# Two of the adds over each tile handed from VectorE to adding DMAs, and the second layer's weights prepared at other times

### What does this kernel compute?

```python
e = jnp.stack([tbl_f[ids[:, f]] for f in range(39)], axis=1)     # (512, 39, 16)
x0 = xk = e
for W in (f0, f1, f2):           # W: (fields of xk * 39, 128)
    z = jnp.einsum('bfd,bgd->bfgd', x0, xk).reshape(b, f * g, d)
    cur = jnp.einsum('bpd,pm->bmd', z, W)                        # (512, 128, 16)
    outs.append(cur); xk = cur
z = jnp.sum(jnp.concatenate(outs, axis=1), axis=-1)              # (512, 384)
h = jnp.concatenate([z, dense_ctx], axis=1)
h = relu(h @ W_top1 + b_top1); h = relu(h @ W_top2 + b_top2)
return h @ W_top3                                                # (512, 1)
```

### What does the change do?

For each tile, the add of the third and fourth group of `scaled` onto the first two (128x1024, L539) and the add of the fifth group's three fields (128x384, L547) are no longer VectorE's. GpSimd issues two adding DMAs within SBUF: the first in the tile's last slot, as soon as four groups are scaled; the second, onto the first group's place, in slot 1 of the next tile (`FOLD_AT`), when the first DMA has landed and the fifth group is scaled. A two-element add stands before each on GpSimd. VectorE adds the second group's place (slot 2) and the first's (slot 3) into `sums`, and does the last two steps in slot 4. At the start, the first piece of the second layer's weights is loaded ahead of the first layer's, and transposed, rounded and subtracted before the first embeddings; the second piece is transposed after the third of the first layer's seven matmuls, the last one after all of them, and the second batch of embeddings is split before the last piece.

```diff
@@ -36,7 +37,9 @@
 LAST_A = A_FIELDS[-1][1] - A_FIELDS[-1][0]
 MACS = 1 + 4 * (GROUPS - 1)
 
-TAIL = 5
+TAIL = 3
+
+FOLD_AT = 1
 
 
 W1_PIECES = [(0, 4), (4, 8), (8, 10)]
@@ -147,7 +150,7 @@
 
         scaled = sb("scaled", [128, 2, GROUPS, 4, MAPS])
         sums = sb("sums", [128, 2, 4, MAPS])
-        pace = sb("pace", [128, 1, FH], i32)
+        pace = sb("pace", [128, 2, FH], i32)
         x2t = sb("x2t", [128, 2, SUBS, MAPS])
         diag_sb = sb("diag_sb", [128, 2, SB, F0 + 1])
 
@@ -209,6 +212,10 @@
         a_group_done = sem("a_group_done")
         macs = sem("macs")
         scaled_ready = sem("scaled_ready")
+
+        halved = [sem("halved0"), sem("halved1")]
+        folded = [sem("folded0"), sem("folded1")]
+        paced = sem("paced")
         tail_step = sem("tail_step")
         x2t_ready = sem("x2t_ready")
 
@@ -236,15 +243,12 @@
 
             return not isinstance(t, int) or 0 <= 4 * t + k < CHUNKS
 
-        def slots(eng, one, first=None, second=None):
+        def slots(eng, one, first=None):
 
             one(0, -2)
             if first:
                 first()
-            one(0, -1)
-            if second:
-                second()
-            for k in range(PER_BT + 1):
+            for k in range(-1, PER_BT + 1):
                 one(0, k)
             with eng.Fori(1, B // BT - 1) as t:
                 for k in range(1, PER_BT + 1):
@@ -261,6 +265,10 @@
                 return t - 1, HALVES + h
             return None, None
 
+        def adds_of(t, k, s):
+
+            return 16 * SUBS // 2 * 4 * t + 16 * (SUBS // 2 * k + s // 2 + 1)
+
         def tile_of(t, k, s):
             return SUBS * 4 * t + SUBS * k + s
 
@@ -274,14 +282,19 @@
             sp.dma_start(sel_sb[:, 0:SEL_F], sel.bitcast(bf16)[:, 0:SEL_F]).then_inc(consts_in, 16)
             sp.dma_start(sel_sb[:, SEL_3:SEL_COLS], sel.bitcast(bf16)[:, SEL_3:SEL_COLS]).then_inc(consts_in, 16)
             sp.dma_start(eye_sb[:, :], eye_mask).then_inc(consts_in, 16)
+            def load_w1(p):
+                lo, hi = W1_PIECES[p]
+                sp.dma_start(s_sb[:, GG * lo:GG * hi, :], w1[:, GG * lo:GG * hi, :]).then_inc(w1_in[p], 16)
+
+            load_w1(0)
             sp.dma_start(w0_raw[:, 0, :, :], w0a).then_inc(w0_in, 16)
             sp.dma_start(w0_raw[:, 1, :, :], w0b).then_inc(w0_in, 16)
             sp.dma_start(ids_sb[:, :, :], ids).then_inc(ids_in, 16)
             sp.dma_start(table_rows_sb[:, :, :], table_rows).then_inc(ids_in, 16)
 
             sp.wait_ge(first_in[0], 16 * FQ)
-            for p, (lo, hi) in enumerate(W1_PIECES):
-                sp.dma_start(s_sb[:, GG * lo:GG * hi, :], w1[:, GG * lo:GG * hi, :]).then_inc(w1_in[p], 16)
+            load_w1(1)
+            load_w1(2)
             sp.wait_ge(first_in[1], 16 * FQ)
             sp.dma_start(w2_sb[:, :, :], w2).then_inc(late_in, 16)
             sp.dma_start(wt1_sb[:, :, :], wt1).then_inc(late_in, 16)
@@ -354,6 +367,35 @@
                     pool.indirect_dma_start(
                         out=e_sb[0:rows, i, :], out_offset=None, in_=tables,
                         in_offset=bass.IndirectOffsetOnAxis(ap=ids_now[0:rows, 0, i:i + 1], axis=0)).then_inc(e_in, 16)
+
+            def keep_pace(before):
+
+                if not isinstance(before, int) or before > 0:
+                    pool.wait_ge(paced, before)
+                nc.gpsimd.tensor_tensor(pace[0:1, 1:2, 0:2], table_rows_sb[0:1, :, 0:2], table_rows_sb[0:1, :, 0:2],
+                                        ALU.add).then_inc(paced, 1)
+
+            def sum_scaled(t, k, h):
+
+                s, i = h // GROUPS, h % GROUPS
+                if i == GROUPS - 1 and exists(t, k):
+
+                    pool.wait_ge(scaled_ready, HALVES * 4 * t + HALVES * k + h)
+                    keep_pace(2 * tile_of(t, k, s))
+                    part = scaled[:, s % 2, :, :, :]
+                    pool.dma_start(part[:, 0:2, :, :].rearrange("p g f m -> p (g f m)"),
+                                   part[:, 2:4, :, :].rearrange("p g f m -> p (g f m)"),
+                                   accum_op=ALU.add).then_inc(halved[s % 2], 16)
+                before = (k, s - 1) if s > 0 else (k - 1, SUBS - 1)
+                if i == FOLD_AT and exists(t, before[0]) and (exists(t, k) or s == 0):
+                    tile, buf = tile_of(t, before[0], before[1]), before[1] % 2
+                    part = scaled[:, buf, :, :, :]
+                    pool.wait_ge(halved[buf], adds_of(t, before[0], before[1]))
+                    pool.wait_ge(scaled_ready, GROUPS * tile + GROUPS)
+                    keep_pace(2 * tile + 1)
+                    pool.dma_start(part[:, 0, 0:LAST_A, :].rearrange("p f m -> p (f m)"),
+                                   part[:, GROUPS - 1, 0:LAST_A, :].rearrange("p f m -> p (f m)"),
+                                   accum_op=ALU.add).then_inc(folded[buf], 16)
 
             def slot(t, k):
                 diag_at, copy_at = s_at(k)
@@ -372,9 +414,10 @@
                             x0c[:, (k - 1) % 4, s:s + 1, :].broadcast_to([128, SB, F0 + 1]),
                             mask.rearrange("p (b a) -> p b a", a=1).broadcast_to([128, SB, F0 + 1]),
                             ALU.mult).then_inc(diag_ready, 1)
+                    sum_scaled(t, k, h)
                     if k % 2 == 1 and h == GATHER_AT + 1 and exists(t, k + 3):
 
-                        nc.gpsimd.tensor_tensor(pace[:, :, :], table_rows_sb[:, :, :], table_rows_sb[:, :, :],
+                        nc.gpsimd.tensor_tensor(pace[:, 0:1, :], table_rows_sb[:, :, :], table_rows_sb[:, :, :],
                                                 ALU.add)
                     if k % 2 == 1 and h >= GATHER_AT and exists(t, k + 3):
                         gather(2 * t + (k + 3) // 2, h - GATHER_AT)
@@ -401,6 +444,7 @@
                                          w1_banks[r][:, 0:(hi - lo) * MAPS].rearrange("p (i m) -> p i m", m=MAPS),
                                          ACT.Copy).then_inc(w1_hi_ready, 1)
 
+            round_w1(0)
             turn_out(0)
 
             def slot(t, k):
@@ -482,7 +526,7 @@
                 round_w1(1)
                 round_w1(2)
 
-            slots(act, slot, lambda: round_w1(0), rest_of_w1)
+            slots(act, slot, rest_of_w1)
 
         @block.vector
         def _(dve):
@@ -524,6 +568,7 @@
                                             w1_hi[:, 4 * lo + r:4 * hi:4, :].bitcast(fp32),
                                             ALU.subtract).then_inc(w1_lo_ready, 1)
 
+            low_w1(0)
             dve.wait_ge(pads_ready, 4)
             split_first(0)
             dve.wait_ge(w0_in, 32)
@@ -534,27 +579,20 @@
 
                 tile = tile_of(t, k, s)
                 part, acc = scaled[:, s % 2, :, :, :], sums[:, s % 2, :, :]
-                if step == 0:
-                    dve.wait_ge(scaled_ready, GROUPS * tile + 4)
-                    nc.vector.tensor_tensor(part[:, 0:2, :, :], part[:, 0:2, :, :], part[:, 2:4, :, :],
-                                            ALU.add).then_inc(tail_step, 1)
-                if step == 1:
+                if step == 2:
+
+                    dve.wait_ge(halved[s % 2], adds_of(t, k, s))
+                    dve.wait_ge(macs, mac_count(tile, GROUPS - 1, 3))
+                    nc.vector.tensor_tensor(acc, acc, part[:, 1, :, :], ALU.add).then_inc(tail_step, 1)
+                if step == 3:
+                    dve.wait_ge(folded[s % 2], adds_of(t, k, s))
                     dve.wait_ge(tail_step, TAIL * tile + 1)
-                    nc.vector.tensor_tensor(part[:, 0, :, :], part[:, 0, :, :], part[:, 1, :, :],
-                                            ALU.add).then_inc(tail_step, 1)
-                    dve.wait_ge(scaled_ready, GROUPS * tile + GROUPS)
-                    dve.wait_ge(macs, mac_count(tile, GROUPS - 1, 3))
-                    nc.vector.tensor_tensor(acc[:, 0:LAST_A, :], acc[:, 0:LAST_A, :],
-                                            part[:, GROUPS - 1, 0:LAST_A, :], ALU.add).then_inc(tail_step, 1)
-                if step == 2:
-                    dve.wait_ge(tail_step, TAIL * tile + 3)
                     nc.vector.tensor_tensor(acc, acc, part[:, 0, :, :], ALU.add).then_inc(tail_step, 1)
-                if step == 3:
-                    dve.wait_ge(tail_step, TAIL * tile + 4)
+                if step == 4:
+                    dve.wait_ge(tail_step, TAIL * tile + 2)
                     nc.vector.tensor_tensor(acc[:, 0:2, :], acc[:, 0:2, :], acc[:, 2:4, :],
                                             ALU.add).then_inc(tail_step, 1)
-                if step == 4:
-                    dve.wait_ge(tail_step, TAIL * tile + 5)
+                    dve.wait_ge(tail_step, TAIL * tile + 3)
                     if not isinstance(t, int) or 4 * t + k >= 2:
 
                         dve.wait_ge(s_done, tile - 2 * SUBS + 1)
@@ -624,14 +662,13 @@
                     dve.wait_ge(pair_done, i + 1)
```

(21 more changed lines are left out.)

### What did one profiled run look like?

How to read it: one execution, slowest core, us unless ns; L and a number is a source line. 1 busy time by engine, 2 the same in 40 slices (tenths; PEclk the granted TensorE clock), 3 DMA queues, 4 the chain that set the end, 5 groups by cost and what they waited for, 6 DMA issues and landing times.

```text
span 784.1 us, 12253 instructions
## 1 busy us (share of the span) xinstructions
PE 700.7 (89%) x3327; PEld 501.2 (64%) x3327; DVE 647.9 (83%) x1665; ACT 430.6 (55%) x1403; POOL 232.8 (30%) x247
## 2 busy tenths in 40 slices
PE   0788899988989999988989999889999999999977
PEld 0345666666667876656766777656766787666756
DVE  0559799989998869979999669997999869999960
ACT  0245557566665547546655436665566446666741
POOL 6750617032812307030820504303461000010100
PEclk9979899999999999989999999998999999999989
DMA  3740121202020110202120120201212020110000
GB/s 81 285 124 12 28 59 25 63 3 83 6 82 2 52 34 11 77 2 68 22 65 21 20 70 3 69 17 27 60 21 67 1 74 9 36 47 1 1 0 1
DMA packets 23421, 33.95 MB, mean 43 GB/s; under 512 B 7815, under 2 KB 10615, under 8 KB 22966
## 3 DMA queue, kind: packets, MB, share of 16 engines
q1 hardware_dynamic: 18230, 31.84, 13.3%
q0 software_dynamic: 5120, 1.29, 1.6%
HBM read 9.13 MB, written 0.00 MB: 12 GB/s over the span
## 4 chain that ended last, share of the span: by engine, by line
PE 58%; DVE 24%; issue 8%; DMA 3%; ACT 3%; SPq 2%; POOL 1%; DVEq 1%; ACTq 0%; POOLq 0%
PE x_ps L719 10%; DVE sums L603 10%; PE v_ps L694 7%; PE v_ps L696 6%; PE v_ps L695 6%; PE a_ps L694 5%; PE a_ps L696 5%; PE a_ps L695 5%; PE s_ps L745 4%; PE s_ps L814 3%; DVE z_sb L577 3%; DMA b_sb<-a_sb 3%; DVE scaled L539 2%; DVE sums L547 2%; ACT scaled L476 2%
## 5 line engine op out<-in xcount | busy, mean ns | idle before, releaser
L476 ACT ACTIVATE scaled<-a_ps,x0c 128x128 f32<-128x128 f32 x1216 | 348.7, 368 | 289.2 <-PE a_ps L696 286.2
L603 DVE SCALAR_TENSOR_TENSOR sums<-v_ps,x0c,sums 128x128 f32<-128x128 f32 x1024 | 286.7, 341 | 60.4 <-PE v_ps L696 59.4
L694 PE MATMUL v_ps<-w_hi,x_hi 128*128 128x512 f32 x320 | 172.6, 539 | 16.0 <-DVE sums L603 14.0
L354 POOL DMA_INDIRECT e_sb<-in_tables,ids_now x140 | 155.6, 1111 | 40.6 <-issue 39.9
L370 POOL TENSOR_TENSOR diag_sb<-x0c,eye_sb 128x320 f32<-128x320 f32 x64 | 54.3, 851 | 368.8 <-PE s_ps L814 368.3
L719 PE MATMUL x_ps<-z_sb,w_sb 117*128 117x512 f32 (+1 forms) x210 | 115.8, 633 | 30.6 <-DVE z_sb L577 16.9
L696 PE MATMUL v_ps<-w_hi,x_lo 128*128 128x512 f32 x320 | 129.0, 403 | 0.0
L695 PE MATMUL v_ps<-w_lo,x_hi 128*128 128x512 f32 x320 | 129.0, 403 | 0.0
L694 PE MATMUL a_ps<-w_hi,x_hi 128*128 128x512 f32 (+1 forms) x320 | 124.9, 390 | 0.0
L695 PE MATMUL a_ps<-w_lo,x_hi 128*128 128x512 f32 (+1 forms) x320 | 124.1, 388 | 0.0
L696 PE MATMUL a_ps<-w_hi,x_lo 128*128 128x512 f32 (+1 forms) x320 | 123.9, 387 | 0.0
(11 more groups left out here) (76 smaller groups left out, 584.7 us busy)
## 6 DMA issues: line engine op xcount, KB each, us to landing
b_sb<-a_sb SPq DMA_DIRECT2D x300, 78.0 KB
w_sb<-in_w SPq DMA_DIRECT2D x1, 2496.0 KB
e_sb<-in_tables,ids_now POOLq DMA_INDIRECT x140
s_sb<-in_w SPq DMA_DIRECT2D x2, 1024.0 KB, 6.2
wt_sb<-in_wt SPq DMA_DIRECT2D x1, 768.0 KB
s_sb<-in_w SPq DMA_DIRECT2D x1, 512.0 KB, 8.1
wt_sb<-in_wt SPq DMA_DIRECT2D x1, 512.0 KB
w_raw<-in_w0a SPq DMA_DIRECT2D x1, 409.5 KB
```

Source lines behind the costliest of these rows:

```text
L354: pool.indirect_dma_start(out=e_sb[0:rows, i, :], out_offset=None, in_=tables, in_offset=bass.IndirectOffsetOnAxis(ap=ids_now[0:rows, 0, i ...
L476: last = nc.scalar.activation(scaled[:, s % 2, i, j, :], a_ps[n % 2][:, j * MAPS:(j + 1) * MAPS], ACT.Copy, scale=x0c[:, k % 4, s, lo + j: ...
L603: nc.vector.scalar_tensor_tensor(out=sums[:, s % 2, j, :], in0=v_ps[n % 2][:, j * MAPS:(j + 1) * MAPS], scalar=x0c[:, k % 4, s, lo + j:lo ...
L694: nc.tensor.matmul(to, high, w_high, start=True, stop=False)
```

### What were the times without the change?

| what | before |
|---|---|
| measured median | 783.26 us |
| the profiled execution, its span | 786.0 us, 784.1 us |
| busy in the span: PE, DVE, ACT, POOL | 700.7, 647.9, 430.6, 232.8 us |
| mean granted TensorE clock | 0.965 of full |
| page, adds of `scaled`, L539 (128x1024) | 64 of 1255 ns, 80.3 us |
| page, gathers on POOL, L354 | 140 of 1111 ns, 155.6 us |
| page, queue q1 (hardware queue) | 31.84 MB in 13.3% of 16 engines' span |
| DVE waiting for `v_ps` before L603, 110 to 750 us | 53.1 us in 44 waits |
| PE weight load waiting for DVE L603, same stretch | 32.6 us in 62 waits |

### What was expected?

VectorE was taken to set the pace where the change acts, TensorE next at 9.4 us a tile. 783 less 54 (50 tiles, 4 start) gave 729, plus 4 for late DMAs: 733 us, range 708 to 790.

### Did it help?

The edit cost 13.7% of the run time.

The changed kernel takes 890.82 us (median of ten runs, 886.86 to 899.61) against 783.66 us for the kernel before in the same runs: ratio 1.1366, 95% interval 1.1328 to 1.1405. It is 107 us slower; the forecast was 733 us.

The account below looks back on a forecast made before the run.

Parts of the forecast that it names:

- 4 for late DMAs: Whole kernel: 4 us added to 729 us for adding DMAs that land late, giving 733 us.
- a lone copy: Adding DMAs' flight: estimated from a 78 KB copy that landed in 2.32 us and the hardware queue's rate.
- 11 us for the pair of DMAs: Each tile's chain of two adding DMAs with GpSimd's issues: estimated at 6.5 + 4.5 = 11 us.
- a loop over two tiles of 19 us against 20: DMA chain to VectorE's slot 3 of the next tile: about 11 + 8 = 19 us, under twice 10.
- GpSimd held up between gathers and waits: Slower case, every tile: VectorE stalls in slot 3; 25 us for two tiles, about 830 us; slower by over 0.2%: 0.18.
- VectorE's relief: Some 45 tiles: VectorE's work falls by 1.81 us, tile from 11.1 to 10.0 us, 1.1 us saved each, 50 us.
- TensorE's own need: Each tile, next bound after VectorE: five groups 6.8, first layer 1.5, diagonal and turning matmuls about 1.1, 9.4 us.
- 4 were forecast: Start: first weight piece's 2.48 us subtraction and transposes, and part of the second's, leave the path, 4 us.

### Why the forecast of a faster kernel was wrong

The main cause: each tile's two adding DMAs move 704 KB over the DMA engines that also carry the shift copies of the next chunk's first layer, and they add a chain of waits, GpSimd's above all, to an order that has no room for it. With the whole change the kernel takes 890.82 us. With both DMAs cut to 8 KB it takes 788.55 us, so their bytes make 102 us of the loss. The step of the forecast that failed is the price of the DMAs: the sum had one term for them, "4 for late DMAs". The same kernel with neither the adds nor the DMAs takes 752.39 us, so that term measured 138.4 us.

**The shift copies were left out of the sum.** The forecast priced the adding DMAs' own flight from a lone copy and never asked what they do to others. Three copies of 78 KB stand at a chunk's end between the rotated fields and the first layer's first product. The one on the chain took 2.3 to 3.0 us before and 4.1 to 5.4 us after, since the 512 KB add of the chunk's last tile is issued in the same microseconds: at 11 of 15 chunk ends it went out 0.7 to 1.9 us before that copy, and at these 11, and no others, a copy stood in the chain. VectorE's wait for copies rose from 6.2 us (110 to 750 us) to 36.1 us (110 to 850 us). Part of this is only that a relieved VectorE arrives earlier: with neither adds nor DMAs it waited 13.4 us (110 to 750 us) for copies that landed in 2.3 us. TensorE waits behind it and then runs matmuls of 0.43 us instead of 0.23, at 1.2 instead of 2.4 GHz (behind one such stall the mean granted clock of 4 us was 0.57). The best price is from runs with the copies left out: there the adding DMAs cost 48.2 us (821.49 us against 773.31 with the adds on VectorE), with the copies 111.9 us (890.82 against 778.88). So 63.7 us of the net loss needs the copies. A second kernel shows that the DMAs cost much even when nobody needs their result: with adding DMAs of the same sizes into a buffer that no engine reads, it takes 843.16 us, 90.8 us above the 752.39 us without them. That these runs put 64.3 us between it and 778.88 us, so near to 63.7, is luck; the two differences hold different things. The Trainium skill, "DMA: Bandwidth & Descriptors", section "Queues, rings and completion order", says that each DMA engine takes turns between its queues packet by packet; slower copies on one queue while another is loaded agree with it, and the turns themselves no run here shows.

**The waits were judged by VectorE's slot alone.** The forecast put 11 us for the pair of DMAs and found them early enough, counting a loop over two tiles of 19 us against 20. Their flights were no worse than that: medians of 4.8 and 3.0 us from issue to landing, 7.8 us together. But the loop had one value for a landing where the first DMA's ran from 4.2 to 7.0 us, and no place for GpSimd, which issues in order. It stood 147.5 us waiting for its own first DMA, and gathers and the diagonal matrices for TensorE stood behind; TensorE waited 33.0 us for those matrices, and VectorE 40.8 us for the sums (110 to 850 us). With the waits for the tile's own DMAs removed and the bytes kept, the kernel was 47.7 us faster (843.16 us), although the copies were slower in it, 5.1 to 6.4 us. The forecast had named this mechanism for its unlikely case, "GpSimd held up between gathers and waits", at 830 us. That much was right, and what it lacked were the copies.

**VectorE's relief was mis-sized: 50 us forecast, 26.5 us measured.** With adds and DMAs both left out the kernel takes 752.39 us, against 778.88 us with the adds on VectorE and the new start. The forecast took a tile as 11.1 us long, from nine tiles in 100 us, and saved 1.1 us in each of 45. That stretch holds last layers. A plain chunk before took 39.5 us from copy to copy (178.96 to 218.49 us in its chain), 9.9 us a tile, and TensorE's own need was put at 9.4 us, so hardly half a microsecond was there to gain. Four plain chunks together gained 6.0 us, 0.4 us a tile. Six chunks with last layers, 24 tiles where the forecast allowed for some 19 in all, gained 4.2 us together. VectorE's high busy share (17.2 of 18 us) was read as the only bound, while TensorE's beside it was 17.2 too.

**Even DMAs of hardly any bytes would not have paid.** With 8 KB in each DMA, issues and waits stay: 788.55 us, 36.2 us above the kernel without them, more than the relief. GpSimd, 1% of the chain before, had 13% of it.

**The start was right.** Alone it makes 778.88 us, a gain of 4.6 us (2.9 to 8.0 by its interval) where 4 were forecast. How it comes is only read from the trace: the second chunk's first layer starts at 47.50 instead of 52.34 us.

The sum, in one order of taking steps: 783.5 before, - 4.6 the start, - 26.5 the adds off VectorE, + 36.2 issues and waits of small DMAs, + 102.3 their bytes, 890.8 us. Each of these times is known to within 2.5 to 4 us (95%). Against the unchanged kernel in the same runs the relief comes out as 26.5 us too (0.9930 less 0.9592 of 783.66 us). How the 102 us divide between slower copies and longer flights of the sums themselves was not run apart. The copies' 63.7 us and the waits' 47.7 us come from different kernels and don't add up to it; that the copies are the larger part is likely, not shown.

### What carries over to other kernels?

Work handed to a DMA can be paid for by whatever else the DMA engines carry, here by the shift copies: list the transfers that lie on the path, with the slot in which each is issued, and look whether the new one meets them, before its own latency is weighed. An engine that waits in order for the DMA it has issued holds up whatever it does next; ask who needs that. And a relieved engine gains only down to the next bound, which is read from a stretch of one kind, never from a mean over several.

### What did the runs show of the hardware that was not expected?

- An adding DMA within SBUF landed in 4.8 us for 512 KB and 3.0 us for 192 KB (medians of 64). The 8 KB ones landed in a median of 2.2 us (the second of each tile).
- Nearly the same DMA on 117 partitions (468 KB) landed in 7.1 us where the one on 128 partitions (512 KB) took 4.7: fewer bytes, 1.5 times the time. Why, no run here shows.
- A stall is paid twice: at a chunk's end matmuls of 512 columns followed each other in 0.43 us instead of 0.23 after TensorE had stood still for 3.7 us, and the mean granted clock of the 4 us from 564 us was 0.57.
- Copies of 78 KB on the hardware queue landed in 2.3 to 3.0 us in the chain before, and in 4.1 to 5.4 us beside an adding DMA of 512 KB.
